# A layer norm's factor and the tokens' squared sums from a variance already at hand, on GpSimd

### What is the reference?

```python
def _layernorm(x, axis=-1, eps=1e-05):
    m = jnp.mean(x, axis=axis, keepdims=True)
    v = jnp.var(x, axis=axis, keepdims=True)
    return (x - m) / jnp.sqrt(v + eps)

# splat attention, on tokens = _layernorm(h)
t_sq = jnp.sum(tokens * tokens, axis=-1, keepdims=True)
dist_sq = jnp.maximum(t_sq - 2.0 * cross + c_sq, 0.0)
...
h = h + _L0_attn_ref(_layernorm(h, axis=-1), ...)
h = h + _L0_ffn_ref(_layernorm(h, axis=-1), ...)
# inside _L0_ffn_ref, on x = _layernorm(h): a second norm with the same eps
h = _layernorm(x, ln1_g, ln1_b)
q = (h @ Wq).reshape(Bb, Ss, H, Dh)
```

### Which lines change?

The squared sum of a normed token is D times variance times factor squared, and the variance of a normed row is variance times factor squared, with mean zero. So the two passes that measure these (two squares on ScalarE, `bn_stats` and `bn_aggr` on VectorE) are dropped, and GpSimd works them out on 128x2 numbers: two products for the tokens; two products, an addition and a power for the residual. The factor D moves into the distance addition, and the last scaling has no mean to subtract.

```diff
@@ GpSimd
+        def token_norms(i):
+            inv_std(i, 0)
+            pool_t.start(pool, i)
+            rstd_a.wait(pool, i, 1, alone=passed_pool)
+            pool_t.link(g.tensor_tensor(tsq, var0, rstd, ALU.mult))
+            dist_ready.wait_before(pool, i, 1, alone=passed_pool)
+            g.tensor_tensor(tsq, tsq, rstd, ALU.mult).then_inc(tsq_ready.sem, 1)
+            pool_t.end()
+
+        def residual_norms(i):
+            inv_std(i, 1)
+            pool_x.start(pool, i)
+            rstd_a.wait(pool, i, 2, alone=passed_pool)
+            pool_x.link(g.tensor_tensor(var3, var0, rstd, ALU.mult))
+            pool_x.link(g.tensor_tensor(var3, var3, rstd, ALU.mult))
+            pool_x.link(g.tensor_tensor(var3, var3, eps2[:], ALU.add))
+            hn_ready.wait_before(pool, i, 1)
+            g.tensor_tensor(rstd3, var3, halfneg[:], ALU.pow).then_inc(rstd_x3.sem, 1)
+            pool_x.end()
...
         def image_round(i, a_=True, b_=True, c_=True):
             if a_:
-                inv_std(i + 1, 0)
+                token_norms(i + 1)
             if b_:
                 weights(i, 1, w1hi, w1lo)
                 weights(i, 2, w2hi, w2lo)
             if a_:
-                inv_std(i + 1, 1)
-                inv_std(i + 1, 2)
+                residual_norms(i + 1)
@@ ScalarE
-        def token_squares(i):
-            t0_ready.wait(act, i, 1)
-            for t in range(NS):
-                last = s.activation(sqj[:, t, :], t0[:, t, :], ACT.Square, accum_out=tsq[:, t:t + 1])
-            tsq_ready.sig(last)
...
             if a_:
-                token_squares(i + 1)
                 splat_tokens(i + 1)
@@ VectorE, distances
-            dve_a.link(v.tensor_tensor(dist, dist, tsq.unsqueeze(2).broadcast_to([P, NS, K]), ALU.add))
+            dve_a.link(v.scalar_tensor_tensor(dist, tsq.unsqueeze(2).broadcast_to([P, NS, K]), float(D), dist, ALU.mult, ALU.add))
@@ VectorE
         def normed_residual(i):
             rstd_a.wait(dve, i, 2)
             dve_a.link(normed(x3_of(i), h2, mv, rstd), alone=passed_dve)
-            stats(dve_a, x3_of(i), st, mv, var, var_a)
 
         def attention_input(i):
-            rstd_a.wait(dve, i, 3)
-            hn_ready.sig(normed(t0, x3_of(i), mv, rstd))
+            rstd_x3.wait(dve, i, 1)
+            for t in range(NS):
+                last = v.tensor_scalar(t0[:, t, :], x3_of(i)[:, t, :], rstd3[:, t:t + 1], None, ALU.mult)
+            hn_ready.sig(last)
             dve_a.end()
```

More of the change, by code:

```diff
@@ L199, in build @@
     var, rstd = wk(2), wk(2)
+    var3, rstd3 = sb("var3", [P, 2])[:], sb("rstd3", [P, 2])[:]
+    var0 = mv[:, :, 1]
     stc = wk(12).rearrange("p (t n) -> p t n", t=NS)
@@ L219, in build @@
     tri = sb("tri", [P, P])
-    halfneg = sb("halfneg", [P, 2])
+    halfneg, eps2 = sb("halfneg", [P, 2]), sb("eps2", [P, 2])
     kone = sb("kone", [P, 1])
@@ L321, in build @@
     h_ld = cnt("h_ld", 1, 16)
-    var_a, rstd_a = cnt("var_a", 3), cnt("rstd_a", 3)
+    var_a, rstd_a, rstd_x3 = cnt("var_a", 2), cnt("rstd_a", 2), cnt("rstd_x3")
     t0_ready, tsq_ready = cnt("t0_ready"), cnt("tsq_ready")
@@ L343, in build @@
     w_ld, w_hi, w_lo = cnt("w_ld", 2, 16), cnt("w_hi", 4), cnt("w_lo", 2)
-    dve_a, dve_b, dve_c = Chain(sem("dve_a"), 12), Chain(sem("dve_b"), 1), Chain(sem("dve_c"), 2)
+    dve_a, dve_b, dve_c = Chain(sem("dve_a"), 10), Chain(sem("dve_b"), 1), Chain(sem("dve_c"), 2)
     dve_ctx = Chain(sem("dve_ctx"), 7)
-    pool_c = Chain(sem("pool_c"), 2)
+    pool_c, pool_t, pool_x = Chain(sem("pool_c"), 2), Chain(sem("pool_t"), 1), Chain(sem("pool_x"), 3)
     READER = ["D", "A", "A", "D"] + ["D"] * 8 + ["A", "D"] + ["A"] * 8
@@ L534, in _ @@
         g = nc.gpsimd
-        for c in (rstd_a, rstd_c, m_ready, mhl_ready, pool_c.c, w_hi, w_lo, product_ready):
+        for c in (rstd_a, rstd_x3, rstd_c, tsq_ready, m_ready, mhl_ready, pool_c.c, pool_t.c, pool_x.c, w_hi, w_lo, product_ready):
             c.open(pool)
@@ L540, in _ @@
         g.memset(halfneg[:], -0.5).then_inc(const_pool, 1)
+        g.memset(eps2[:], EPS).then_inc(const_pool, 1)
         g.memset(vext, 1.0).then_inc(const_pool, 1)
@@ L544, in _ @@
         g.memset(wscale[:], WS).then_inc(const_pool, 1)
-        pool.wait_ge(const_pool, 8)
+        pool.wait_ge(const_pool, 9)
         g.affine_select(out=ident[:], in_=ident[:], compare_op=ALU.not_equal, fill=1.0, base=0,
                         pattern=[[-1, P]], channel_multiplier=1).then_inc(const_pool, 1)
-        pool.wait_ge(const_pool, 9)
+        pool.wait_ge(const_pool, 10)
         g.affine_select(out=tri[:], in_=ones[:], compare_op=ALU.is_gt, fill=0.0, base=0,
@@ L553, in _ @@
             g.memset(blk[RB * q:RB * (q + 1), RB * q:RB * (q + 1)], 1.0).then_inc(const_pool, 1)
-        pool.wait_ge(const_pool, 9 + G4)
+        pool.wait_ge(const_pool, 10 + G4)
         n = 0
@@ L630, in _ @@
         band_product(NG - 1)
-        for ln in range(3):
-            inv_std(0, ln)
+        token_norms(0)
+        residual_norms(0)
         rec_stored.wait(pool, NG - 1, 1)
@@ L692, in _ @@
         s = nc.scalar
-        for c in (product_sum, v_taken, band_exp, tsq_ready, t0T_ready, aff_exp, ut_ready, z_ready, hhT_ready, k_hi, q_hi, big_act,
+        for c in (product_sum, v_taken, band_exp, t0T_ready, aff_exp, ut_ready, z_ready, hhT_ready, k_hi, q_hi, big_act,
                   negmT_ready, mT_ready, logit_read):
@@ L817, in _ @@
         band_sum(NG - 1)
-        token_squares(0)
         band_exps(NG - 1)
@@ L885, in _ @@
         step(v.memset(rscale[:, 7:10], 1.0 / 4))
-        dve.wait_ge(const_pool, 9 + G4)
+        dve.wait_ge(const_pool, 10 + G4)
         step(v.tensor_copy(ident16[:], ident[:]))
@@ L1373, in _ @@
             c.open(pe)
-        pe.wait_ge(const_pool, 9 + G4)
+        pe.wait_ge(const_pool, 10 + G4)
         def part_sums(g):
```

### Where does the old version spend its time?

The page is one execution under the profiler, slowest core; times in us unless marked ns, Lnnn a source line. Parts: engine busy times, 40 slices in busy tenths (PEclk is TensorE's granted clock), DMA queues, the critical chain, the costliest instruction groups (busy, mean ns, idle before and its releaser), DMA issues.

```text
span 1358.6 us, 27806 instructions
## 1 busy us (share of the span) xinstructions
PE 1061.3 (78%) x8438; PEld 740.0 (54%) x8439; DVE 877.2 (65%) x1728; ACT 432.1 (32%) x830; POOL 556.5 (41%) x544
## 2 busy tenths in 40 slices
PE   0001489999999999999999862499999999999940
PEld 0001345544555555544555431389999999989930
DVE  5999667767787887777877628435554444444427
ACT  0000123444443444444443431233333333333300
POOL 6111223444443545444344431345555555555420
PEclk9999579889999999999999975699999999999975
DMA  8111111111111111111111002012222222222129
GB/s 209 62 62 39 62 48 34 45 63 46 59 57 62 40 45 62 62 46 62 54 62 53 32 27 30 28 58 69 69 69 69 69 73 74 69 73 67 39 83 311
DMA packets 70472, 89.74 MB, mean 66 GB/s; under 512 B 15888, under 2 KB 61360, under 8 KB 69296
## 3 DMA queue, kind: packets, MB, share of 16 engines
q1 hardware_dynamic: 62048, 67.13, 15.7%
q0 software_dynamic: 8400, 22.32, 5.5%
HBM read 58.23 MB, written 31.20 MB: 66 GB/s over the span
## 4 chain that ended last, share of the span: by engine, by line
PE 65%; DVE 17%; issue 10%; DMA 3%; SPq 1%; POOL 1%; ACT 1%; DVEq 0%; POOLq 0%; ACTq 0%
PE acc L1684 15%; PE big L1674 15%; PE acc L1477 9%; DVE work L1092 5%; PE big L1487 4%; PE big L1451 4%; PE big L1468 4%; PE big L1452 3%; PE big L1454 2%; DVE work L1087 2%; DMA work<-y_rows 1%; DMA expert_w<-in_L_tok_bd 1%; PE px L1404 1%; PE px L1437 1%; DVE expert_w L911 1%
## 5 line engine op out<-in xcount | busy, mean ns | idle before, releaser
L1684 PE MATMUL acc<-expert_w,work 128*128 x1872 | 213.4, 275 | 5.1 <-DVE work L1320 4.9
L1674 PE MATMUL big<-work,expert_w 128*128 128x256 f16 x1872 | 214.1, 275 | 3.0 <-ACT work L844 3.0
L851 ACT ACTIVATE work<-big,work 128x256 f32<-128x256 f32 x312 | 122.2, 475 | 276.6 <-DVE work L1320 236.9
L1674 PEld LDWEIGHTS big<-work,expert_w 128*128 x1872 | 184.7, 99 | 26.1 <-issue 3.4
L1684 PEld LDWEIGHTS acc<-expert_w,work 128*128 128x128 f16 x1872 | 183.0, 98 | 27.0 <-issue 5.5
L1331 DVE SCALAR_TENSOR_TENSOR work<-acc,work 128x256 f32<-128x256 f32 x78 | 29.4, 419 | 194.0 <-PE acc L1684 188.4
L1092 DVE TENSOR_REDUCE work<-big 128x4 f32<-128x1024 f32 x128 | 149.0, 1216 | 5.5 <-PE big L1468 5.4
L583 POOL TENSOR_TENSOR work<-work,halfneg 128x2 f32<-128x2 f32 x48 | 35.2, 734 | 267.5 <-DVE work L1023 267.5
L776 ACT ACTIVATE work<-big 128x1024 f32<-128x1024 f32 x128 | 126.7, 1024 | 54.9 <-PE big L1468 54.3
L1477 PE MATMUL acc<-work 128*32 128x256 f32 x1024 | 130.6, 411 | 0.0
L1468 PE MATMUL big<-work 64*128 64x256 f16 x1024 | 100.4, 286 | 26.0 <-DVE work L1087 16.5
(11 more groups left out here) (262 smaller groups left out, 1760.7 us busy)
## 6 DMA issues: line engine op xcount, KB each, us to landing
work<-in_L_ffn_W SPq DMA_DIRECT2D x32, 512.0 KB, 4.0
work<-y_rows SPq DMA_DIRECT2D x32, 256.0 KB, 4.1
expert_w<-in_x SPq DMA_DIRECT2D x4, 1024.0 KB, 5.1
rec_rows<-expert_w SPq DMA_DIRECT2D x4, 1024.0 KB, 4.0
work<-rec_rows SPq DMA_DIRECT2D x16, 256.0 KB, 2.8
h_rows<-work SPq DMA_DIRECT2D x16, 256.0 KB, 2.2
x_rows<-work SPq DMA_DIRECT2D x16, 256.0 KB, 2.2
m_rows<-work SPq DMA_DIRECT2D x16, 256.0 KB, 2.2
```

Source lines behind the costliest of these rows:

```text
L851: last = s.activation(hf[:, f, :], big[:, half, k * TT:(k + 1) * TT], ACT.Gelu_apprx_tanh, bias=b1e[:, bass.ds(e * FC + f, 1)], scale=1.0 ...
L1674: last = t_.matmul(dst, w[:, bass.ds(e * (NC * F) + (c * F + f * P), P)], x[:, c, :], start=(n == 0 and c == 0), stop=(n == 2 and c == NC ...
L1684: last = t_.matmul(acc[:, 2 * t, :], x[:, f, t * P:(t + 1) * P], w[:, bass.ds(e * (FC * D) + f * D, D)], start=(f == 0 and n == 0), stop=( ...
```

### How long did it take before?

| | us |
|---|---|
| median of 3 runs | 1358.95 |
| lowest, highest | 1352.86, 1370.3 |
| span of the profiled execution | 1358.6 |
| busy PE (TensorE) | 1061.3 (78%) |
| busy DVE (VectorE) | 877.2 (65%) |
| busy POOL (GpSimd) | 556.5 (41%) |
| busy ACT (ScalarE) | 432.1 (32%) |

### What was expected?

VectorE's maxima were taken to bound a round's first half and TensorE its second; perhaps 0.1 us times 15 rounds plus 0.2 us ahead of the loop, about 2 us off 1358.95, gave 1357 us, between 1346 and 1369.

### What happened to the run time?

Change in run time: +0.62%.

| | us |
|---|---|
| before, median of 20 runs (lowest, highest) | 1364.99 (1352.86, 1376.48) |
| after, median of 20 runs (lowest, highest) | 1369.57 (1361.35, 1383.34) |
| ratio after to before, 95% interval | 1.0062 (1.0033 to 1.0090) |
| span of the profiled execution, before and after | 1358.6 and 1368.8 |

The change made the kernel slower by 0.6%, some 8 us; the interval of the ratio leaves 1 out, so this is more than noise.

A forecast was written before the change was run, and what follows sets the result against it.

The forecast's parts named there:

- the removed VectorE statistics and ScalarE squares: Image loop, round's second half: VectorE gains 1.3 us and ScalarE 0.8 us, both slack because they wait for other work.
- The GpSimd chain: Image loop: five more GpSimd operations per round; the second variance's work ends near 554.0, ahead of the last scaling.
- The small products on GpSimd: Image loop, GpSimd: each added operation takes about as long as the power, 0.69 us.
- GpSimd's work on the expert weights: Image loop: pushed 1.5 us by two products, but preceding inputs come 1.4 us earlier; still starts near 564.3.
- a VectorE operation that meets GpSimd's weight subtraction: Image loop: if weights start 1.5 us later, meetings cost 1.4 us times 15, giving 1380 us; slower by over 2% 0.05.
- The 1.70 us: Image loop: time of a VectorE addition on the path that met the weight subtraction at 577.48, instead of 0.2 us.
- the sum: Whole kernel: 0 on the path per round, perhaps 0.1 us times 15, plus 0.2 us ahead of the loop; about 2 us.

### Why was the prediction wrong: the round was summed at one TensorE clock?

The main cause of the measured loss is TensorE's clock. The change moved the parts of a round against one another, and in the image loop the clock then stood at 1.2 instead of 2.4 GHz for some 61 us between 300 and 770 us of the trace, against some 14 us before. The mean granted clock from 200 to 750 us went from 0.966 to 0.934, which is 0.03 times 550, or 17 us of full-speed TensorE work; the loop, from the cast in its first round to that in its last, took 12.6 us more. Rounds without a fall of the clock took 37.7 to 38.1 us before and 37.3 to 37.6 us after; those with one took 38.8 to 42.6 and 39.3 to 42.9 us, and there were seven of them in 15 before and eleven after. The proof is the run that all but holds the clock: with 14 unused matmuls more in each round, placed where TensorE waits, the clock was 1.00 after and 0.99 before, and the changed kernel took 1327.4 us against 1342.1 us for the earlier one with the same matmuls. The same change that costs 0.6% as made is worth 1.1% there: some 6 us by rounds that are 0.4 us shorter, and some 7 us by two falls of the clock that the earlier kernel kept even with the matmuls.

Point by point:

- That the change would stay within 2% held, but not the direction: a gain of 2 us was forecast, and the kernel lost some 8.
- That the removed VectorE statistics and ScalarE squares lie beside the path was right as far as TensorE's stretch goes: the scaled tile was ready nearly 3 us early before and after. A round without a fall of the clock became some 0.3 us shorter, where 0.1 us was forecast.
- The GpSimd chain was mis-sized without harm. The small products on GpSimd were priced like a power, near 0.7 us; they took 0.20 us, and the chain on the second variance 2.4 us instead of 3.7.
- GpSimd's work on the expert weights was forecast to start as before. It started about half a microsecond earlier in its round, and met VectorE's small operations less: their stalls fell from some 32 to some 20 us over 550 us of the loop. That a VectorE operation that meets GpSimd's weight subtraction is dear was right, and was the way in which the prediction saw the kernel become slower; it is not what happened. The 1.70 us that it took for such a meeting came from a round in which the clock had fallen; in the round just ahead, without a fall, the same addition took 0.31 us. The Trainium skill, on the page "SBUF — State Buffer" under "Who interferes with whom", says that a VectorE instruction with two SBUF inputs contends with a GpSimd instruction that reads SBUF, that the shared pair of ports is an exclusive lock, and that the order of issue decides who blocks. The trace of the changed kernel with two more matmuls agrees: a distance operation that began 0.16 us after the subtraction took 2.02 us and not 0.19, and ended with it.
- The step that failed is the sum, "0 on the path in a round, perhaps 0.1 us from small shifts, times 15". It took a round as a fixed length and TensorE at one speed, so that a change of the clock stood at nothing, without a reason given. What the runs showed in its place is a loop that took 12.6 us more, with the low clock lasting 94 us of it instead of 47. The trace of before already had rounds from 37.7 to 40.6 us in mid-loop, and low-clock stretches of 3 to 4 us in four rounds; the prediction read one as a collision only. Because of this the range, 1346 to 1369, was also too narrow for a kernel whose rounds jump by 3 to 5 us. It was laid around too low a starting value as well: 1358.95 us is the median of three runs, and twenty runs have 1364.99. Of the 12.6 us between the forecast of 1357 us and the measured 1369.6, 6 us come from there and say nothing of the change.
- Of the two parts of the change, the second norm's factor alone took 1385.3 us and the squared sums alone 1390.3 us, both slower than the two together, with clocks of 0.90 and 0.88. And two matmuls of 0.11 us in a stretch where TensorE is busy anyway made the changed kernel 17 us slower and the earlier one not slower at all. So no single removed or added operation carries the loss; it goes with the position of the parts in time. In the run with the two matmuls and in that with the squared sums alone renewed collisions between VectorE and GpSimd have a share besides the clock: TensorE waited some 6.6 us behind them in either trace.

What stays open is why a given arrangement has long low stretches and another short ones. The traces show the place: the long falls after the change begin behind VectorE's maxima, in the matmuls ahead of the cast with which a round's second half starts, and last 10 to 14 us; the short ones before begin some 2 us behind that cast and last 3 to 4 us. In both kernels TensorE's wait for the maxima (0.65 us) and for the cast (0.8 to 1.0 us) stand nearby, and fillers in these two places all but ended the falls. Which of the two places matters was not tried. The Trainium skill, "TensorE: Matmul & The Clock Gate", Part 1, says that the throttled clock is the default, that activity releases the throttle, and that only two states of it were seen. The rows agree as to the two states: fully low stretches stand at 0.50 and the others at 1.00.

### What carries over to other kernels?

Where a loop keeps TensorE nearly busy with short waits, look at the granted clock round by round before pricing a change; a gain of 0.4 us per round can be lost, and each half of a good change can look worse than the whole, because the clock falls in other rounds. Hold the clock first (here 14 more unused matmuls in a round, where TensorE waits, took 1364 us to 1342 us by themselves), and judge other changes on top of that. A change that only takes work off an engine with slack still moves everything that the engine releases, so two arrangements should be compared before it is called useless or harmful.

### What did the hardware show that was not expected?

- TensorE can stay at half clock while it is busy the whole time: from 466 to 470 us of the changed kernel it was busy for 4.00 of 4.00 us at 0.50, and only came back after 478 us.
- In the kernel with the second norm's factor alone the falls come at 398, 439 and 480 us and again at 562, 603 and 643 us, 41 us apart, in step with rounds that then last about 41 us each. Whether the slow rounds keep the falls going was not tested.
- A GpSimd product on 128x2 numbers took 0.20 us, a power on the same shape 0.69 us.
